# A table for the row-maxima look-ahead of two causal attentions, late expert values, shared PSUM turns and DVE adds in the last rounds

## Chip, cores and metric

One Trainium2 chip, all 8 cores running the same program on their own data. The metric is the device time of the slowest core in microseconds (us). The five engines of a core are TensorE (PE), VectorE (DVE), ScalarE (ACT), GpSimd (POOL) and SyncE (SP, which only issues DMAs here). Each engine takes its own instructions strictly in order and waits for others on semaphores.

## What is computed

The kernel is a two-layer block (a scan layer, then a causal attention with expert values, then a plain causal attention, then a small attention with a mixture of experts). The change touches the two causal attentions, which are, for a sequence of 1024 rows and 128 features:

```python
# L0 ffn: causal attention, 8 heads of 64, one of 8 experts per row and head
gates = sigmoid((x @ w_gate).reshape(b, n, HEADS, EXPERTS).transpose(0, 2, 1, 3))
gm = one_hot(argmax(gates, -1), EXPERTS) * gates
values = einsum('bhne,ehdk,bnd->bhnk', gm, value_experts, x)
attn = softmax(where(causal_mask, min, einsum('bhid,bhjd->bhij', q * SCALE, k)))
out = einsum('bhij,bhjk->bhik', attn, values)
out = einsum('bhne,ehkd,bhnk->bhnd', gm, output_experts, out).sum(axis=1)

# L1 attn: causal attention, 16 heads of 64
weights = softmax(where(causal, Q @ K.T * scale, -inf))
y = einsum('bhmv,hdv->bmd', weights @ V, P_o)
```

## The kernel before

I call the first of them the MoE attention and the second the plain attention. One class, `Attention`, and one set of builder functions (`att_pe`, `att_act`, `att_pool`, `att_dve`) write both; `moe` tells them apart. Heads go in pairs. The MoE attention has 4 rounds of two heads, the plain one 8.

**One round** has 16 slots, u = 0 to 15. Slot u belongs to key block j = u // 2 (128 keys) and head h = u % 2. `scores(u)` on PE writes keys x queries of head h into banks 2 and 3 (head 0) or 4 and 5 (head 1); the width is 1024 - 128j queries, so slots get shorter. ACT takes the exponential (e0 to e15, L1528) into one of two buffers `Pq` per head, POOL adds it to `acc` for the softmax sum (a0 to a15, L1597 for j = 0 and L1601), and `weighted(j)` on PE (L1384) multiplies it with the values into banks 0 and 1, after every odd slot from 3 on. scores(u) waits for e(u-2), e(u) waits for weighted(j-2) and a(u-4). At the end ACT copies the sums out (`o`, L1538). The `tail` of a round stands in slot 1 of the next: PE sums `acc` over keys (L1395, after a15 and `o`), ACT takes Ln and Exp (L1508, L1513), DVE multiplies (`n`, L1692). POOL's a0 of the next round waits for the PE part of that tail.

**The look-ahead.** The exponential needs the maximum of each query's row. So during round r the kernel computes for the two heads of round r+1: `qk` (keys and queries in three-part products, L644 to L646, two banks; ACT copies L1491 and L1492; DVE remainders L1657 and L1660), `twice` and `dup` (ACT, L1500 and L1502), 12 tiles of scores per head `(i, f)` (PE L1349 with a mask L1352; DVE maximum L1674), `M` (L1634), `last` (a transpose on PE, L1318; DVE writes `R`, L1637), and the values. In the MoE attention each head has 8 value steps V0 to V7: PE three matmuls (L644 to L646) for all experts, DVE multiplies with the gates (L1683), and then DVE adds the experts up for even steps (L1643), POOL in three adds for odd ones (L1580, L1582, L1584). In the plain attention one V per head is 8 fp32 matmuls of 64 columns (L1344, 16 records) and an ACT copy (L1496).

**What sets the order.** `plan` deals the items into slots by counts: head 0 has qk in slot 0, its items in slots 3 to 7 (four per slot in the MoE attention, two to four in the plain one) and `last` in slot 8; head 1 has qk in slot 8, its items in slots 9 to 14 (three or four each; 9 to 13 in the plain one) and `last` in slot 15. A slot has three parts: before the scores, after them, and after `weighted`. Head 0's items take turns in banks 6 and 7, head 1's in 6, 7, 2 and 4 (2 and 4 are not needed by the scores from slot 8 on); a PE item waits until DVE has read the item that last had its bank. The look-ahead for round 0 is done by itself before it, head 0 and head 1 in turn, every V among them; I call it the opening. In the MoE opening PE also turns the gates (`turn_pe`, L1745 and L1748, banks 6 and 7) and ACT copies them (`turn_act`, L1757).

In round 0 the exponentials overwrite the buffer `vtmp1` of head 1's products, so e0 waits for V7 of both heads.

## Time and profile before

| | us |
|---|---|
| median of 3 runs (1443.9 to 1445.74) | 1445.39 |
| the profiled run | 1442.35 |
| its span on the slowest core | 1440.6 |
| MoE opening, to the first exponential | 480.0 to 538.2 |
| MoE rounds 0 to 2, each with look-ahead | 56.1, 55.5, 58.0 |
| MoE round 3, without look-ahead | 25.2 |
| plain opening, to the first exponential | 836.0 to 870.6 |
| plain rounds 0 to 6, each with look-ahead | 41.3, 42.6, 41.4, 41.6, 41.2, 41.1, 41.1 |
| plain round 7, without look-ahead | 25.1 |

Over the whole span PE is busy 85%, DVE 61%, ACT 46% and POOL 43%. A round is counted from its first exponential to that of the next one. "Busy" of PE counts matmuls from issue to the modelled end, and neighbours overlap, so the start-to-start distance of matmuls is the better measure of what PE needs. A number in square brackets at the end of a timeline row is how long the engine sat idle before it and what released it.

### The profile page before, as it was taken

The page shows a single profiled execution, that of the slowest core. Times are in us where ns is not written, and L with a number is a line of the kernel's source. Part 1 is how long each engine was busy: PE and PEld are TensorE (multiplying, and loading weights), DVE is VectorE, ACT ScalarE, POOL GpSimd, SP SyncE. Part 2 cuts the span into 40 slices and gives each one's busy share as a digit, 9 for nine tenths or more (in the row PEclk, how much of TensorE's full clock was granted, in tenths as well). Part 3 has the DMA queues.
Part 4 walks back from the last instruction along what each step waited for, and adds up shares of the span by engine and source line. Part 5 has one row for each costly group of instructions (what it writes and reads, how often), then busy time and mean ns, then how long its engine had stood idle before and what let it go on. Part 6 is the DMA issues. An engine that isn't in the chain of part 4 may idle for free.

```text
span 1440.6 us, 20879 instructions; the slowest of 8 cores (1431.8 to 1440.6 us)
## 1 busy us (share of the span) xinstructions
PE 1221.7 (85%) x6136; PEld 703.4 (49%) x6136; DVE 879.0 (61%) x1334; ACT 665.7 (46%) x889; POOL 613.9 (43%) x509
## 2 busy tenths in 40 slices
PE   5779999999997468888889978999999987788867
PEld 2567776767664344544533345555555543122223
DVE  4877878778883776776524464555555523677322
ACT  4347475666653414334410044455555542267723
POOL 8645555565552437666530005555455572000000
PEclk8668899999999699899979988899999998689969
DMA  5000000000000100100000000000000001000000
GB/s 162 13 2 2 3 2 4 2 4 3 3 3 7 32 19 1 48 1 1 1 1 30 11 15 7 6 7 7 7 7 1 1 22 51 0 1 1 1 1 7
DMA packets 8747, 17.80 MB, mean 12 GB/s; under 512 B 3200, under 2 KB 5120, under 8 KB 8096
## 3 DMA queue, kind: packets, MB, share of 16 engines
q1 hardware_dynamic: 8640, 16.47, 3.9%
q8 instruction: 55, 0.90, 0.3%
q14 instruction: 52, 0.43, 0.1%
HBM read 15.81 MB, written 0.66 MB: 11 GB/s over the span
## 4 chain that ended last, share of the span: by engine, by line
PE 62%; DVE 14%; issue 12%; ACT 11%; DVEq 0%; DMA 0%; ACTq 0%; POOL 0%; POOLq 0%
PE PS L1384 7%; PE PS L1349 5%; PE PS L1441 4%; PE PS L1367 4%; PE PS L1368 3%; PE PS L723 3%; PE PS L644 2%; PE PS L1894 2%; PE PS L646 2%; PE PS L645 2%; DVE arena L1674 2%; PE PS L1916 2%; PE PS L1395 2%; PE PS L760 2%; PE PS L1880 2%
## 5 line engine op out<-in xcount | busy, mean ns | idle before, releaser
L1601 POOL TENSOR_TENSOR arena<-arena 128x896 f32<-128x896 f32 (+6 forms) x168 | 215.3, 1296 | 112.3 <-ACT arena L1528 111.6
L1528 ACT ACTIVATE arena<-PS 128x1024 f32<-128x1024 f32 (+3 forms) x192 | 124.8, 650 | 275.5 <-PE PS L1368 149.8
L1674 DVE TENSOR_REDUCE arena<-PS 128x1 f32<-128x512 f32 (+3 forms) x288 | 150.2, 551 | 115.8 <-PE PS L1352 102.6
L1349 PE MATMUL PS<-KA,QA 128*128 128x512 f32 (+3 forms) x288 | 114.8, 433 | 49.4 <-DVE arena L1674 20.1
L1367 PE MATMUL PS<-QA,KA 128*128 128x512 f32 (+3 forms) x288 | 120.8, 420 | 7.4 <-DVE QB L1637 5.3
L1384 PE MATMUL PS<-arena 128*64 128x512 f32 (+3 forms) x576 | 119.6, 530 | 1.5 <-ACT arena L1528 1.5
L1349 PEld LDWEIGHTS PS<-KA,QA 128*128 128x128 f32 x288 | 59.2, 210 | 106.7 <-issue 103.2
L1597 POOL TENSOR_TENSOR arena<-arena,one_col 128x1024 f32<-128x1024 f32 x24 | 45.0, 1894 | 148.2 <-ACT arena L1528 86.7
L1368 PE MATMUL PS<-QB,KB 72*128 72x512 f32 (+3 forms) x288 | 103.7, 361 | 0.0
L2029 DVE TENSOR_REDUCE arena<-PS 128x1 f32<-128x512 f32 x128 | 82.5, 685 | 27.5 <-PE PS L1894 26.8
L1843 POOL TENSOR_TENSOR arena<-arena 128x512 f32<-128x512 f32 x4 | 5.1, 1272 | 171.9 <-ACT arena L1965 171.9
L1075 DVE TENSOR_TENSOR arena<-PS,arena 128x512 f32<-128x512 f32 x64 | 44.1, 689 | 55.7 <-PE PS L723 45.0
L723 PE MATMUL PS<-arena 128*128 128x256 f32 x256 | 73.9, 414 | 4.6 <-ACT arena L908 2.5
L1984 ACT ACTIVATE arena<-PS 128x1024 f32<-128x1024 f32 x64 | 64.4, 1024 | 26.9 <-PE PS L1905 26.8
L1367 PEld LDWEIGHTS PS<-QA,KA 128*128 128x128 f32 x288 | 59.6, 207 | 30.1 <-issue 27.8
L898 ACT ACTIVATE arena<-PS 128x512 f32<-128x512 f32 x64 | 38.2, 596 | 74.8 <-PE PS L711 64.8
L1717 DVE TENSOR_TENSOR arena<-arena,PS 128x1024 f32<-128x1024 f32 x36 | 43.6, 1221 | 46.0 <-PE PS L1430 38.0
L1441 PE MATMUL PS<-arena 128*128 128x512 f32 x128 | 65.2, 634 | 4.2 <-DVE arena L1717 4.2
L1692 DVE TENSOR_TENSOR arena<-arena 128x1024 f32<-128x1024 f32 x12 | 25.2, 2101 | 62.9 <-ACT arena L1513 62.9
L1894 PE MATMUL PS<-arena,scan_w 64*128 64x512 bf16 x128 | 47.5, 429 | 17.7 <-DVE arena L2029 17.5
L1087 DVE SCALAR_TENSOR_TENSOR arena<-arena,PS 64x64 f32<-64x64 f32 x192 | 53.8, 280 | 13.0 <-PE PS L735 1.8
L556 POOL TENSOR_TENSOR arena<-arena 128x1024 f32<-128x1024 f32 x16 | 38.0, 2372 | 52.7 <-DVE arena L1054 52.7
(346 smaller groups left out, 2897.3 us busy)
## 6 DMA issues: line engine op xcount, KB each, us to landing
scan_w<-in_proj SPq DMA_DIRECT2D x3, 1024.0 KB, 13.6
arena<-in_moe_v SPq DMA_DIRECT2D x4, 512.0 KB, 5.5
arena<-in_moe_out SPq DMA_DIRECT2D x4, 512.0 KB, 5.3
scan_w<-in_ffn_experts SPq DMA_DIRECT2D x1, 2048.0 KB, 11.1
scan_w<-in_scan_out SPq DMA_DIRECT2D x1, 1024.0 KB, 18.8
arena<-in_att_qk SPq DMA_DIRECT2D x8, 128.0 KB, 2.1
arena<-in_mod SPq DMA_DIRECT2D x1, 768.0 KB, 7.6
xT<-in_x SPq DMA_DIRECT2D x1, 512.0 KB, 4.9
```

Of the source, the lines that this page charges most:

```text
L723: last = mm(bank(5)[:, 2 * P * k:2 * P * k + 2 * P], Bro[par][:, P * c:P * c + P], Cblk[:, c].rearrange("n h t -> n (h t)"), start=True, s ...
L1349: last = mm(B[:, 0:k1 - k0], QA[:, par, h, P * i:P * i + P], KA[:, par, h, k0:k1], start=True, stop=not diag, skip_group_check=True)
L1367: mm(o, KA[:, par, h, P * j:P * j + P], QA[:, par, h, q0:q1], start=True, stop=False, skip_group_check=True)
L1368: last = mm(o, KB[0:KR, par, h, P * j:P * j + P], QB[0:KR, par, h, q0:q1], start=False, stop=not diag, skip_group_check=True)
L1384: last = mm(bank(i)[64 * h:64 * h + 64, q0 - HALF * i:q1 - HALF * i], V1[:, par, j, h, :], Pq[:, j % 2, h, q0:q1], start=(j == 0), stop=(j ...
L1441: last = mm(bank(i), wo_e[:, r % 2, e, :], v2(masked[:, e % 2, :])[i], start=(n == 2), stop=(n == NOUT), skip_group_check=True)
L1528: act.activation(Pq[:, j % 2, h, P * j:T], bank(2 + 2 * h, 2)[:, P * j:T], ACT.Exp).then_inc(*S.s_act.step(f"e{u}"))
L1601: pool.tensor_tensor(acc[:, h, P * j:T], acc[:, h, P * j:T], Pq[:, j % 2, h, P * j:T], ALU.add).then_inc(*S.s_pool.step(f"a{u}"))
L1674: dve.tensor_reduce(dst, B[:, 0:n], AX.X, ALU.max).then_inc(*S.m_dve.step(name))
L1894: mm(bank(6 + h), Qs[g][a][row, P * i:P * i + P], v2(Ks[g][a])[f][row], start=True, stop=True, tile_position=(64 * h, 0)).then_inc(*fm_pe. ...
L1984: act.activation(P4[:, k % 2, 2 * a:2 * a + 2].rearrange("p a t -> p (a t)"), bank(2 + 2 * a, 2), ACT.Exp).then_inc(*fa_act.step(f"e{u}"))
L2029: dve.tensor_reduce(mhalf[:, 2 * a + h, f, i:i + 1], bank(6 + h), AX.X, ALU.max).then_inc(*fm_dve.step(f"x{a}{n}{h}"))
```

## The change

- Two tables, `SLOTS` (rounds) and `OPENING`, name each look-ahead step with its slot, part and order. A step marked "-" belongs to the round that is running, not to the next. `plan`, `first_plan`, `pair_items` and `plan_act` are gone; ACT and DVE take the steps of a slot in table order.
- MoE values: V2, V3, V4, V6 of head 0 and V2, V6 of head 1 are made in slots 1 to 7 of their own round. `weighted(j)` waits for the values of block j only. In the opening, V7 of both heads and V4 of head 1 come after the last `last`.
- Banks: `bank_turns` gives each step the bank (6 or 7; from slot 8 on also 2 and 4; in the opening any of the eight) that was taken longest ago, and the wait for whoever held it.
- The last round of each attention: the adds of odd slots (head 1) go to DVE (`add`, a copy for j = 0), POOL keeps head 0.
- Plain attention: V0 and V1 are now key blocks 0 to 3 and 4 to 7 of both heads, 4 fp32 matmuls of 128 columns each instead of 8 of 64.
- DVE reads the gates in place; the copy `gmp` (L1652) is gone.
- Weights for round p+2 are rounded by ACT in slot 12 (was 6), POOL's part follows in slot 13 (was 8). SP loads the weights of round r only after the values of round r-2 are done too.
- The gates' turn comes after V11 in the opening (was after the ninth step) and waits for the two banks alone.

```diff
+        SLOTS = {
+            True: (
+                " |  | qk1 qk0 twice0",
+                " | V10 V00 x010 twice1 | x020 V60-",
+                " | x000 V21- | ",
+                " | V20- x030 | x040 V30-",
+                " | V40- | x041",
+                " |  | x060 V50",
+                "dup0 |  | x050",
+                "x061 | x051 V61- x070 | V70",
+                " | x100 x071 x110 x130 | V11 V01 x120",
+                " | x140 | ",
+                " | V31 | V41 x151",
+                " |  | x150 V51 last0 x161",
+                " |  | x171",
+                " |  | x160 x170",
+                " |  | dup1 x141",
+                " | V71 | last1",
+            ),
+            False: (
+                " | qk0 twice0 | ",
+                " |  | V0",
+                " | x030 | ",
+                " | x040 x010 | x000",
+                " | qk1 | ",
+                " | twice1 | ",
+                " |  | dup0 x020",
+                "x041 | x050 | ",
+                "x170 x051 x060 |  | ",
+                " | x061 x100 V1 x140 x120 x160 | x150",
+                "x110 | x071 | ",
+                " | x070 | x130 last0 x171",
+                " |  | ",
+                " | dup1 | x151",
+                " |  | x141 x161",
+                " |  | last1",
+            ),
+        }
+        OPENING = {
+            True: (
+                "V01 qk1 qk0 dup1 V00 V11 turn0 x100 x110 x000 x030 x010 V10 x150 x041 x120 "
+                "x020 V31 twice1 x151 x040 dup0 x141 V50 x051 x130 V51 x070 x050 x060 x161 x171 "
+                "x160 x071 x061 x170 x140 last0 twice0 last1 V70 V71 V41 "
+            ),
...
+            for p in range(ROUNDS[moe]):
+                for u in range(2 * NT):
+                    for what, h, r in steps_in(moe, p, u):
+                        if what in ("qk", "last") or is_item(what):
+                            for f in (0, 1) if what == "qk" else (None,):
+                                take((what, h, r, f), p, (6, 7, 2, 4) if u >= NT and what != "last" else (6, 7))
...
+                if moe:
+                    for h in range(2):
+                        pe.wait_ge(*(S.v_pool.upto(f"aV{j}{h}", r) if j % 2 else S.m_dve.upto(f"sumV{j}{h}", r)))
+                elif j % 4 == 0:
+                    pe.wait_ge(*S.m_act.upto(f"V{j // 4}", r))
...
-                        for c in range(NT):
-                            last = mm(B[:, HD * c:HD * c + HD], hT[:, P * c:P * c + P], wv[:, par, h, 0], start=True, stop=True)
+                        for c in range(4 * h, 4 * h + 4):
+                            last = mm(B[:, P * (c - 4 * h):P * (c - 4 * h) + P].rearrange("t (h k) -> t h k", h=2),
+                                      hT[:, P * c:P * c + P], wv[:, par, :, 0], start=True, stop=True)
...
-                    if u == 6 and p + 2 < S.n:
+                    if u == 12 and p + 2 < S.n:
                         round_weights(act, S, p + 2)
...
+            def add(u, j, r):
+
+                dve.wait_ge(*S.s_act.upto(f"e{u}", r))
+                if j == 0:
+                    dve.wait_ge(*S.t_pe.upto("sum", r - 1))
+                    dve.wait_ge(*S.s_pool.upto("a15", r - 1))
+                    dve.tensor_copy(acc[:, 1], Pq[:, 0, 1]).then_inc(*S.l_dve.step(f"a{u}", r))
+                else:
+                    dve.wait_ge(*S.l_dve.upto(f"a{u - 2}", r))
+                    dve.tensor_tensor(acc[:, 1, P * j:T], acc[:, 1, P * j:T], Pq[:, j % 2, 1, P * j:T], ALU.add
+                                      ).then_inc(*S.l_dve.step(f"a{u}", r))
...
-                    dve.tensor_copy(gmp, pair_gates(p)).then_inc(*S.gmp.step("gmp"))
```

In a token such as x051 the digits are head 0, i = 5, f = 1; in V31 and V0 the last digit is the head (or, in the plain attention, the half).

## Rows read from the trace of the kernel before

**Rows 1.** Work by stretch: PE, PEld, DVE, ACT, POOL busy (instructions), PEclk, DMA, GB/s.
```profile
480.00:538.20 58.20, 34.03 (x138) 22.71 (x138) 49.16 (x69) 10.89 (x16) 23.61 (x30) 0.82 0.04 12
...
594.30:649.80 55.50, 46.89 (x224) 28.07 (x223) 41.16 (x62) 23.17 (x34) 37.15 (x42) 0.96 0.08 24
...
707.80:733.00 25.20, 21.94 (x117) 10.51 (x117) 1.66 (x1) 13.26 (x19) 21.96 (x16) 0.97 0.00 1
...
954.50:995.90 41.40, 38.02 (x208) 22.47 (x207) 22.96 (x37) 23.11 (x35) 22.32 (x17) 0.96 0.02 6
```

**Rows 2.** Waits, 954.5 to 995.9 (plain round 2): us in total, times, longest.
```profile
ACT arena L1528 <- PE PS L1368: 9.5, 6, 3.6
...
ACT arena L1528 <- PE PS L1371: 7.3, 6, 3.2
```

**Rows 3.** Timeline of ACT, same round: start, us, instruction, idle before.
```profile
960.99 0.92 ACT L1528 ACTIVATE arena<-PS 128x896 f32<-128x896 f32 x1
...
966.35 0.81 ACT L1528 ACTIVATE arena<-PS 128x768 f32<-128x768 f32 x1 [2.20 <-PE PS L1368]
...
980.61 0.60 ACT L1528 ACTIVATE arena<-PS 128x512 f32<-128x512 f32 x1 [3.23 <-PE PS L1371]
```

**Rows 4.** Timeline of PE, same round.
```profile
959.68 1.90 PE L1344 MATMUL PS<-arena,hT 128*128 128x64 f32 x16
...
962.64 1.94 PE L1384 MATMUL PS<-arena 128*64 128x512 f32 x8
...
968.39 0.47 PE L1349 MATMUL PS<-KA,QA 128*128 128x512 f32 x1 [1.94 <-DVE arena L1674]
...
970.21 3.25 PE L1384 MATMUL PS<-arena 128*64 128x384 f32 x8
```

**Rows 5.** Groups by line and shape, 594.3 to 649.8 (MoE round 1): busy, mean ns, idle before.
```profile
L1683 DVE TENSOR_TENSOR arena<-PS,arena 128x512 f32<-128x512 f32 x16 | 10.9, 682 | 4.0 <-PE PS L646 4.0
L1643 DVE TENSOR_REDUCE arena<-arena 128x64 f32<-128x512 f32 x8 | 8.5, 1063 | 0.2
L1674 DVE TENSOR_REDUCE arena<-PS 128x1 f32<-128x512 f32 x12 | 8.1, 681 | 3.6 <-PE PS L1352 1.8 <-PE PS L1349 1.7
...
L1580 POOL TENSOR_TENSOR arena<-arena 128x256 f32<-128x256 f32 x8 | 6.8, 850 | 4.3 <-DVE arena L1683 4.3
...
L1657 DVE TENSOR_TENSOR KA<-PS,KA 64x512 fp32r<-64x512 f32 x4 | 2.8, 695 | 3.7 <-ACT KA L1491 3.6
...
L1491 ACT ACTIVATE KA<-PS 64x512 fp32r<-64x512 f32 x4 | 2.4, 594 | 0.1
...
L1466 POOL TENSOR_TENSOR wv_lo<-arena,wv_hi 128x1024 fp32r<-128x1024 f32 x1 | 2.3, 2348 | 0.0
...
L1500 ACT ACTIVATE QA<-QA 64x1024 fp32r<-64x1024 f32 x2 | 2.1, 1057 | 0.1
```

**Rows 6.** Timeline of the MoE opening, 500 to 536 us.
```profile
503.29 1.91 PE L1748 MATMUL PS<-ident,arena 128*8 128x128 f32 x16
...
505.30 2.17 ACT L1757 ACTIVATE arena<-PS 64x512 bf16<-64x512 f32 x4 [17.82 <-PE PS L1748]
...
506.20 0.69 DVE L1683 TENSOR_TENSOR arena<-PS,arena 128x512 f32<-128x512 f32 x1 [3.77 <-PE PS L646]
...
533.01 2.35 DVE L1637 TENSOR_TENSOR QB<-PS,neg_delta 8x1024 fp32r<-8x1024 f32 x2 [0.45 <-PE PS L1318]
```

**Rows 7.** Groups of DVE in the MoE opening, 485.0 to 538.2.
```profile
L1652 DVE COPY arena<-arena 128x128 f32<-128x128 f32 x2 | 1.1, 552 | 0.1
```

**Rows 8.** Timeline of ACT in the last plain round.
```profile
1183.70 0.28 ACT L1528 ACTIVATE arena<-PS 128x128 f32<-128x128 f32 x1 [0.67 <-POOL arena L1601]
```

**Rows 9.** Timeline of POOL in the last plain round.
```profile
1167.53 18.25 POOL L1601 TENSOR_TENSOR arena<-arena 128x896 f32<-128x896 f32 x14
```

**Rows 10.** Timeline of DVE, the multiply `n` in plain round 2 and after the last.
```profile
965.41 2.37 DVE L1692 TENSOR_TENSOR arena<-arena 128x1024 f32<-128x1024 f32 x1
...
1192.50 1.23 DVE L1692 TENSOR_TENSOR arena<-arena 128x1024 f32<-128x1024 f32 x1 [23.84 <-ACT arena L1513]
```

More of the change, by code:

```diff
@@ L1235, in pe_names @@
                 def pe_names(todo):
[L1236 to L1237 removed]
+                    return sum([[(f"qk{h}0", r), (f"qk{h}1", r)] if what == "qk" else [(f"last{h}" if what == "last" else item_name(h, what), r)]
+                                for what, h, r in todo if what not in ("dup", "twice", "turn")], [])
```

399 lines of the change are left out of this document (231 added, 168 removed).

## Prediction

> **What bounds the kernel now.** I read the work by stretch first. A plain round with look-ahead takes 41.4 us, and in it DVE is busy 23.0, ACT 23.1 and POOL 22.3 us; a MoE round takes 55.5 us with DVE at 41.2, ACT at 23.2 and POOL at 37.2 [rows 1]. No engine but PE is near its round, and PE's 38.0 and 46.9 us count overlapping matmuls. By start-to-start distance I get about 27 us of PE work in a plain round and 38 in a MoE round: the scores and the look-ahead tiles are about 30,000 columns, the weighted products (two passes each) 18,400, qk 6,100 and the tail 4,100, at 0.22 to 0.24 us per 512 columns [rows 4], plus V. So both kinds of round lose about 14 us to waiting. The waits say where: in the plain round ACT waits 16.8 us for the scores [rows 2], in twelve pieces, such as 2.20 us before e4 and 3.23 before e8, both behind look-ahead on PE [rows 3]. And PE stands in front of those items: it sat idle 1.94 us because the tile that last had the bank was still to be read by DVE, which was in the middle of `n` [rows 4, 10]. Three or four items in one slot on two banks make PE, which takes everything in order, follow DVE item by item, with the next scores queued behind. The wait that ends last in a look-ahead slot is thus DVE's read of a bank. Without look-ahead the bound is another: the last rounds last 25.2 and 25.1 us [rows 1], POOL's last 14 adds stand in one block of 18.25 us [rows 9], and e15, 22.8 us after e0, waits for POOL [rows 8].
>
> **How I cost the rounds.** I walk one steady round through the 16 slots, each engine in its own order with the durations of the rows: a tile 0.06 to 0.3 us on PE; DVE's maximum 0.2 to 0.6 us apart (0.68 long) [rows 5]; an expert value 0.7 us on PE, 0.6 on DVE and 1.07 more for the sum (even), or 1.7 us on POOL (odd); a DVE remainder 0.70, four per qk; an ACT copy 0.59, four per qk, and 1.06 for `twice` and `dup` [rows 5]; `n` 2.4 [rows 10]; scores 1.05 us at 1024 columns down to 0.25; an exponential 1.03 down to 0.28.
>
> **Plain rounds.** Time 0 is the start of e0. In slot 0 ACT does e0, four copies and now `twice` before e1: 1.03 + 2.4 + 1.06 = 4.5, so e1 starts at 4.6. Then e1, Ln and V0's copy put e2 at 7.3 (before 6.4 [rows 3]), and e3, behind the tail's second Exp, at 9.3. From here on the new order gives back: at most three items stand between two scores until slot 7, on banks read long before. PE does scores 3 (to 7.0), x040 and x010 (7.7), `weighted(0)` (9.5), x000 and scores 4 (10.5): e4 at 10.7 (before 11.8 [rows 3]), where POOL's a0 (6.1) is long done; e5 at 13.9 (behind the copies of qk1), e6 15.8, e7 17.5, e8 19.7 (before 26.1 [rows 3]). Slot 9 holds six items and x150 behind `weighted`, but on four banks and with DVE free: DVE reads the ones of slots 8 and 9 from 18.8 to 23.3, PE is at the scores of slot 10 at 23.5, e10 24.1. e12 27.2, e15 29.7, `o` from 30.5 and e0 again at 31.6. Each V now costs PE 8 records; at 0.12 each (128 columns of fp32, [rows 6]) that is 0.95 us instead of the 1.90 of 16 records [rows 4], 1.9 us less a round, most of it already in the walk; I add 0.4. That makes 32.0. The walk has no half-clock stretch: in today's round PE drops after its idle time from 2.4 to 1.2 GHz, and eight matmuls take 3.25 us where eight wider ones take 1.94 [rows 4]; the round's mean clock is 0.96 [rows 1]. I add 1.4 us for one such stretch. **33.4 us against 41.5, seven times: 290.3 to 233.8, -56.5.** V0 and V1 are both in time: `weighted(0)` waits V0's copy at 7.3, when it could start anyway at 7.1, and V1 is made for the next round. POOL is next: a0 waits for the tail's matmuls (4.1), its adds and weight step are 22.3 [rows 1], so a15 would end at 26.4 at the earliest and ends at 30.9 in the walk: hidden.
>
> **MoE rounds 0 to 2.** Slot 0 has qk1 and then qk0 on the same two banks. PE must wait for DVE's remainders of qk1 (at 3.2 and 4.6), the scores of slot 1 follow at 5.4, and ACT, with eight copies and `twice`, starts e1 at only 7.8; x010 waits its `twice` and V00's bank, the tail comes after it, so POOL's a0 is at 10.7 and e2 at 12.8, twice as late as today. DVE, the engine with the most work, is fed all this time. Then e4 19.6, e6 24.9, e8 29.9, e10 35.3, e12 40.2, e15 44.0, `o`, e0 at 46.5. DVE works some 41 us of the 46.5. The moved weight step costs ACT 1.5 and POOL 0.7 + 2.35 us [rows 5]; on POOL it ends at 46.9, just when qk1 of the next round wants it, up to 0.5 us on the path, and SP's load, which now starts after V61 near 27, has until 40 to land. Late values: V20 and V60 are multiplied and summed 10 us ahead of their `weighted`; V30's POOL adds end at 22 where `weighted(3)` comes at 33. If POOL fell back behind them, PE would stop with the scores queued behind it; there are about 10 us before that. With 1.7 for two short half-clock stretches: **48.2 us against 56.5, three times: 169.6 to 144.6, -25.**
>
> **MoE opening.** DVE is the path: 49.2 busy of 58.2 us [rows 1]. Out of the stretch before R1 go six late values and three that come behind `last`: 6 even ones at 1.75 and 3 odd at 0.6, 12.3 us, and the copies `gmp`, 1.1 [rows 7]. In come waits: the turn still takes PE about 4.9 us (3.1 + 1.9, the last 16 matmuls [rows 6]), today DVE idles 3.8 us behind it [rows 6]. Now x110 needs `twice1`, which ACT does after the turn's copies (2.2 + 1.06), and x000 needs `dup0` and `twice0` as well (2.1): DVE idles about 7.7 us. R1 then ends near 526 instead of 535.4 [rows 6]. Behind it e0 waits for V71's adds on POOL and V41's sum: 4.2 us instead of 2.9. **-8.** Cost of the cover gone: were the two `twice` late by another 2 us, that is 2 us.
>
> **Last rounds.** With half the adds on DVE, POOL needs 11 us. The plain one then follows PE: scores and weighted products end e15 at 19.2 instead of 22.8, the tail starts near 21.1 instead of 25.1, **-4**. The price of a DVE add is not in the trace. The nearest row is `n`, two SBUF inputs of 128x1024: 1.23 us with POOL at rest, 2.37 beside POOL's adds, the 1.1 us being a wait of the chain [rows 10]. Lower bound: all seven adds and the copy at the rate of 1.23, 5.5 us beside POOL's 11. Upper bound: each waits for a POOL add, 5.5 + 11 = 16.5 in line from 2.9, end 19.4. I take the upper one, as adds of both engines alternate, and it costs about 0.3 us against PE's end; at worst the round returns to 25. The Trainium skill (SBUF — State Buffer, section "SBUF: two separate sides") has a DVE instruction with two SBUF inputs and a reading GpSimd instruction exclude each other for their whole length; by that rule the gain is the same 4 us, without it 4.9 at most. In the MoE last round six late values put 4.2 us back on PE, which ends e15 at 23.2: **-1** (range -3 to +2).
>
> **Plain opening**: nothing of DVE's 22.5 us goes, `dup` and V are earlier: **-0.5** (0 to -2).
>
> **The sum.** -8 -25 -1 -0.5 -56.5 -4 = -95 from the profiled run's 1442.35: 1347.3. The median of the runs is 3.0 us above that run, so I forecast **1350**. The rest of the kernel is not touched.
>
> **Rivals.**
> (1) *The stall belongs to the item, not to the crowd.* A plain round has 41.5 - 25.1 = 16.4 us of surcharge for its 28 PE items. If a bank costs a round trip PE, DVE, PE wherever an item stands, the rounds stay and only opening, last rounds and the V steps pay: -8 -5 -7 x 1.9 = -26, 1419. For: the 1.94 us idle came with a single item waiting. Against: DVE was held by `n` then, which happens once a round.
> (2) *The rounds reach their busiest engine.* PE's 27 + 1 us in a plain round, DVE's 43 in a MoE round: 7 x 28.5 and 3 x 44 give -91 and -38, with the rest -142, 1303. For: nothing but waiting keeps them from it. Against: the first four slots are a chain on ACT that the table lengthens.
> (3) *Slower, by slot 0.* qk1 ahead of qk0 on two banks costs a MoE round 6.4 us by e2, the plain `twice` 0.9. If the later slots give nothing back, because DVE comes out of slot 0 with a backlog and its in-order queue keeps holding banks, it is 3 x 6.4 + 7 x 0.9 = +25, less 13 for opening and last rounds: +12, 1457. It decides once slots 2 to 15 take over 43 us in a MoE round and 35 in a plain one. For: DVE has 41 us of work in either order. Against: DVE's backlog is empty at slot 5 in the walk, since it idles 14 us today.
> (4) *The table does not bite*, since DVE's own order now follows it and early tiles stand behind late values: no change, 1445.
>
> **Chances.** Forecast 0.66 (1325 to 1390; that takes a MoE round of 46.5 to 53 and a plain one of 32 to 37), (1) 0.14, (2) 0.10, (3) 0.05, (4) 0.05. The range of 8 in 10 is 1322 to 1395: it leaves out (1), most of (2), (3) and (4) only in part of their spread. About 0.2% is what a measurement of this kernel can tell from no change. Faster by more than that: 0.66 + 0.14 + 0.10 = 0.90; within it 0.04 of case (4), slower the rest of (4) and (3), 0.06.
>
> **What the profile after would show.** Right: plain rounds of 32 to 35 us with e1 near 4.6 and e8 near 20; ACT's waits for scores under 8 us a round; MoE rounds of 47 to 50 with e2 near 13 and DVE busy over 83%; the first MoE exponential near 530; `n` still 2.4; DVE adds longer than 1.1 us beside POOL's. Wrong: PE idle behind DVE's reads in slots 2 to 7 as today (rival 1), `weighted` waiting for value sums, qk1 waiting for POOL's weights, or a plain round that ends with POOL (a15 after 31 us).

## The result and the profile after

| | before | after |
|---|---|---|
| median of the runs, us | 1444.7 | 1369.3 |
| profiled run, us | 1442.35 | 1368.31 |
| first MoE exponential | 533.9 | 528.1 |
| MoE rounds 0 to 2 | 169.3 | 146.5 |
| MoE round 3, e0 to e15 | 22.8 | 25.8 |
| from there to the first plain exponential | 140.0 | 138.4 |
| plain rounds 0 to 6 | 290.3 | 247.6 |
| plain round 7, e0 to e15 | 22.8 | 21.0 |
| from there to the end | 256.9 | 255.4 |

The ratio is 0.9475, with a 95% interval of 0.9457 to 0.9494: 5% faster. The stages are medians over the eight cores of the profiled run. The forecast was 1350 with a range of 1322 to 1395. So the direction and the range held, and the size did not: I forecast -95 us and 75 came. The plain rounds alone hold 14 of the missing 20 us.

The kernel's lines have moved: the scores are L1485, L1486 and L1489 now, the tiles L1464 and L1467, `weighted` L1518, the tail L1530, `last` L1426, V L1458, the exponentials L1663, the adds on POOL L1739 and L1743, DVE's maxima L1808, `M` L1773, `n` L1827, the new DVE copy and adds L1844 and L1847.

Some executions of every kernel here run with the cores of one die at a lower granted clock and are several per cent longer; all ratios, medians over the cores and rows come from the others.

Work by stretch of the kernel after, columns as in [rows 1]: stretches as long as MoE round 1, MoE round 3, plain round 2 and plain round 7. They start up to 2 us ahead of the round's first exponential on this core, which changes little in a loop.

```profile
579.10:628.50 49.40, 45.43 (x225) 26.73 (x226) 41.06 (x62) 23.09 (x33) 37.23 (x43) 1.00 0.09 35
...
676.80:703.00 26.20, 25.80 (x127) 13.49 (x128) 20.55 (x20) 12.24 (x16) 13.99 (x13) 1.00 0.00 1
...
911.00:946.40 35.40, 34.44 (x191) 19.82 (x190) 24.45 (x37) 22.79 (x34) 22.99 (x18) 1.00 0.03 7
1088.60:1112.00 23.40, 23.31 (x124) 11.29 (x124) 12.52 (x10) 13.27 (x19) 11.25 (x10) 1.00 0.00 1
```

Three things stand here. In the plain round PE is busy 34.44 of 35.40 us, 97%; in both last rounds 98% and more. The MoE round has PE at 92% and DVE at 83%. And the granted clock is 1.00 in each of these four rounds, where it was 0.96 and 0.97 [rows 1].

What ACT waits for in the plain round, 911 to 946.4, as in [rows 2]:

```profile
ACT arena L1663 <- PE PS L1489: 8.6, 5, 2.7
...
ACT arena L1663 <- PE PS L1486: 1.9, 2, 1.6
```

10.5 us in 7 pieces, where it was 16.8 in twelve. ACT's timeline of the same round, to hold against [rows 3], shows where they lie (e4, e8 with e9, e10, e12; e0 starts at 912.96):

```profile
924.18 0.81 ACT L1663 ACTIVATE arena<-PS 128x768 f32<-128x768 f32 x1 [1.56 <-PE PS L1486]
...
933.88 1.20 ACT L1663 ACTIVATE arena<-PS 128x512 f32<-128x512 f32 x2 [2.39 <-PE PS L1489]
...
939.00 0.49 ACT L1663 ACTIVATE arena<-PS 128x384 f32<-128x384 f32 x1 [2.60 <-PE PS L1489]
...
943.07 0.38 ACT L1663 ACTIVATE arena<-PS 128x256 f32<-128x256 f32 x1 [2.73 <-PE PS L1489]
```

e4 starts at 11.2, e8 at 20.9, e10 at 26.0 and e12 at 30.1 after e0; the walk had 10.7, 19.7, 24.1 and 27.2. The walk is 0.5 us ahead of the kernel at e4 and 2.9 at e12. PE's timeline of that round says what PE did meanwhile:

```profile
922.69 0.33 PE L1464 MATMUL PS<-KA,QA 128*128 128x128 f32 x1
...
923.26 0.48 PE L1485 MATMUL PS<-QA,KA 128*128 128x512 f32 x1
923.58 0.39 PE L1486 MATMUL PS<-QB,KB 72*128 72x512 f32 x1
923.81 0.39 PE L643 MATMUL PS<-h_hi,wqk_hi 128*128 128x512 f32 x1
924.04 0.40 PE L644 MATMUL PS<-h_lo,wqk_hi 128*128 128x512 f32 x1
...
934.60 1.11 PE L1458 MATMUL PS<-arena,hT 128*128 128x128 f32 x8
...
941.82 0.27 PE L1426 MATMUL PS<-ident,arena 128*8 128x128 f32 x1 [0.38 <-DVE arena L1773]
```

Where matmuls follow each other plainly the distance is 0.23 us for 512 columns (923.81 to 924.04), the price I had used for all of them. But L1485, which comes behind the short mask matmul, holds PE for 0.32 (923.26 to 923.58), a tile of 128 columns for about 0.17 and its mask 0.04. I added up every start-to-start distance of this round, less the idle times in brackets: scores 11.6 us, tiles 7.1, `weighted` 9.0, qk 2.8, tail 1.9, V 1.8, `last` 0.3, together 34.4, and 0.96 us idle. That is the busy column of the window, 34.44. So the busy time of a stretch counts each moment once; what overlaps is only the sum of the durations printed in single rows.

With this reading the round before and the round after can be compared. What PE waited for in plain round 2 of the kernel before (954.5 to 995.9; L1674 is DVE's maximum of a tile, L1500 ACT's `twice`, L1634 `M`), and in this one (911 to 946.4; L1773 is `M`, L1795 DVE's remainder of qk):

```profile
PE PS L1349 <- DVE arena L1674: 1.9, 1, 1.9
PE PS L1349 <- ACT QA L1500: 0.8, 1, 0.8
PE PS L1318 <- DVE arena L1634: 0.6, 1, 0.6
```

```profile
PE PS L1426 <- DVE arena L1773: 0.9, 3, 0.4
PE PS L1464 <- DVE QB L1795: 0.3, 1, 0.3
```

PE idled 3.4 of 41.4 us before and idles 1.0 of 35.4 now (the first of the three waits for `M` began before the window). So of the 6.0 us that a plain round became shorter, 2.4 are waiting and 3.6 are busy time. Of these, 1.9 are V's matmuls (3.7 us before, 1.8 now). The other 1.7 fit the clock: the old round has one stretch at half of the full clock, at 1.2 GHz, which starts 2 us behind the 1.94 us of idling, and half of its 3.4 us is extra:

```profile
970.30:973.60 3.30, 3.30 (x9) 0.89 (x9) 0.69 (x1) 1.36 (x2) 1.80 (x1) 0.50 0.00 0
```

In MoE round 1 PE's idle time went from 8.6 us (55.5 less 46.89 [rows 1]) to 4.0. The longest waits before (594.3 to 649.8) and what is left now (579.1 to 628.5):

```profile
PE PS L1349 <- DVE arena L1674: 2.3, 2, 1.8
PE PS L1318 <- DVE arena L1634: 2.3, 1, 2.3
```

```profile
PE PS L643 <- DVE QB L1795: 3.0, 3, 1.7
```

### The profile page after: what moved, and what is told of

It is laid out like the page before. It is cut to its first block, busy times and chain, and to the rows that moved or that the text cites. A ratio compares the mean times of both kernels' runs of the same rounds, so it can differ in the third digit from the quotient of the medians.

```text
span 1366.8 us, 20986 instructions; the slowest of 8 cores (1361.7 to 1366.8 us)
## 1 busy us (share of the span) xinstructions
PE 1165.7 (85%) x6008; PEld 664.2 (49%) x6008; DVE 906.1 (66%) x1346; ACT 662.8 (48%) x889; POOL 597.8 (44%) x493
## 4 chain that ended last, share of the span: by engine, by line
PE 56%; DVE 17%; ACT 14%; issue 11%; POOL 1%; DVEq 1%; ACTq 0%; POOLq 0%
PE PS L1518 6%; PE PS L1573 5%; PE PS L1464 4%; PE PS L1485 4%; PE PS L1486 3%; DVE arena L1808 2%; PE PS L2046 2%; PE PS L2068 2%; PE PS L643 2%; PE PS L2032 2%; PE PS L1530 2%; DVE arena L2181 2%; PE PS L722 2%; PE PS L645 2%; PE PS L644 2%
## 5 line engine op out<-in xcount | busy, mean ns | idle before, releaser
L1743 POOL TENSOR_TENSOR arena<-arena 128x896 f32<-128x896 f32 (+6 forms) x154 | 201.1, 1321 | 60.9 <-ACT arena L1663 60.2
L1663 ACT ACTIVATE arena<-PS 128x1024 f32<-128x1024 f32 (+3 forms) x192 | 124.5, 650 | 196.6 <-PE PS L1489 97.3
L1808 DVE TENSOR_REDUCE arena<-PS 128x1 f32<-128x512 f32 (+3 forms) x288 | 150.6, 552 | 71.9 <-PE PS L1467 40.7
L1485 PE MATMUL PS<-QA,KA 128*128 128x512 f32 (+3 forms) x288 | 118.7, 413 | 2.7 <-DVE QB L1776 2.5
L1518 PE MATMUL PS<-arena 128*64 128x512 f32 (+3 forms) x576 | 114.0, 502 | 0.5 <-issue 0.3
L1464 PE MATMUL PS<-KA,QA 128*128 128x512 f32 (+3 forms) x288 | 101.8, 403 | 9.9 <-ACT QA L1634 7.1
L1739 POOL TENSOR_TENSOR arena<-arena,one_col 128x1024 f32<-128x1024 f32 x22 | 41.3, 1893 | 151.2 <-ACT arena L1663 88.3
L1486 PE MATMUL PS<-QB,KB 72*128 72x512 f32 (+3 forms) x288 | 100.7, 351 | 0.0
L1464 PEld LDWEIGHTS PS<-KA,QA 128*128 128x128 f32 x288 | 54.4, 198 | 56.9 <-issue 52.8
L722 PE MATMUL PS<-arena 128*128 128x256 f32 x256 | 70.8, 399 | 7.2 <-ACT arena L907 4.2
L1485 PEld LDWEIGHTS PS<-QA,KA 128*128 128x128 f32 x288 | 57.5, 200 | 25.1 <-issue 23.1
L1486 PEld LDWEIGHTS PS<-QB,KB 72*128 72x128 f32 x288 | 55.8, 194 | 2.3
## 6 DMA issues: line engine op xcount, KB each, us to landing
scan_w<-in_ffn_experts SPq DMA_DIRECT2D x1, 2048.0 KB, 11.2
scan_w<-in_scan_out SPq DMA_DIRECT2D x1, 1024.0 KB, 18.7
```

The lines of the kernel that those rows point to most:

```text
L722: last = mm(bank(5)[:, 2 * P * k:2 * P * k + 2 * P], Bro[par][:, P * c:P * c + P], Cblk[:, c].rearrange("n h t -> n (h t)"), start=True, s ...
L1464: last = mm(B[:, 0:k1 - k0], QA[:, par, h, P * i:P * i + P], KA[:, par, h, k0:k1], start=True, stop=not diag, skip_group_check=True)
L1485: mm(o, KA[:, par, h, P * j:P * j + P], QA[:, par, h, q0:q1], start=True, stop=False, skip_group_check=True)
L1486: last = mm(o, KB[0:KR, par, h, P * j:P * j + P], QB[0:KR, par, h, q0:q1], start=False, stop=not diag, skip_group_check=True)
L1518: last = mm(bank(i)[64 * h:64 * h + 64, q0 - HALF * i:q1 - HALF * i], V1[:, par, j, h, :], Pq[:, j % 2, h, q0:q1], start=(j == 0), stop=(j ...
L1663: act.activation(Pq[:, j % 2, h, P * j:T], bank(2 + 2 * h, 2)[:, P * j:T], ACT.Exp).then_inc(*S.s_act.step(f"e{u}"))
```

## The experiments

Each kernel is the changed one with one edit. "Plain rounds" are the seven with look-ahead, "MoE rounds" the three; stages are medians over the cores. The changed kernel is called the kernel after. No experiment puts back the old order of the MoE rounds, so for their 22.8 us the waits above are all the evidence.

### 1. Undo the plain table's order

```diff
-                " | qk0 twice0 | ",
-                " |  | V0",
-                " | x030 | ",
-                " | x040 x010 | x000",
-                " | qk1 | ",
...
+                " | qk0 | ",
+                " |  | twice0",
+                " |  | ",
+                "V0 | x000 | x010",
+                "x020 |  | x030",
+                "x040 | x041 x050 | x051 dup0",
...
+                "qk1 | last0 | twice1",
+                " |  | V1",
+                "x100 | x110 | x120",
...
```

> The changed kernel with the order of before in the plain attention alone (slots and opening; head 0 in slots 0 to 8, head 1 in 8 to 15, its qk in slot 8), V0 and V1 still by halves, banks still by age. Theory A, it is the spread over the slots that shortened the plain rounds from 41.5 to 35.4 us: the plain rounds go back to 39 to 41 us (V by halves keeps up to 1.9), so +25 to +40 us on the changed kernel's 1369. Theory B, it is the banks taken by age and the cheaper V: the rounds stay within 1 us of 35.4, +0 to +7 us.

Measured: 1420.35 us, ratio to the kernel before 0.9858 (0.9823 to 0.9893). The plain rounds take 299.8 us instead of 247.6, which is more than the most I had expected. One of them by stretch, on the slowest core, and PE's longest idle times in it:

```profile
922.26:966.61 44.35, 39.28 (x192) 22.62 (x191) 23.49 (x37) 23.11 (x35) 22.52 (x17) 0.88 0.02 5
```

```profile
936.11 0.57 PE L1464 MATMUL PS<-KA,QA 128*128 128x512 f32 x1 [2.18 <-DVE arena L1808]
...
952.47 0.30 PE L1464 MATMUL PS<-KA,QA 128*128 128x128 f32 x1 [1.67 <-ACT QA L1634]
```

Bank turns by age, the cheaper V and the later weight step stay in this kernel. Over the seven rounds it is still 9.5 us slower than the kernel before; by the medians, rounds 1 to 6 take 42.8 to 44.3 us, where they took 41.1 to 42.6. So without the new order the rest gains nothing. With it the two extra banks are worth 4 us a round (experiment 2) and the cheaper V 1.4 (experiment 9).

The 52 us are 7.5 a round, and 9.0 in the round shown, in two parts. PE idles 5.1 us instead of 1.0: 2.2 behind DVE's read of a tile (first row), 1.7 behind ACT's `twice` (second row), and 0.6 each behind ACT's copy of V and behind `M`. And its busy time is 39.3 instead of 34.4 us for the same 192 matmuls, because the clock is back at 1.2 GHz for part of the round, once behind each of the two long idle times. At a mean of 0.88 that part is 2 x 0.12 x 44.35 = 10.6 us, and half of it, 5.3, is surcharge by this estimate. On core 1 the same idle time goes with a mean clock of 0.92 and a round of 42.9 us.

### 2. Two banks for all of the plain items

```diff
-take((what, h, r, f), p, (6, 7, 2, 4) if u >= NT and what != "last" else (6, 7))
+take((what, h, r, f), p, (6, 7) if not moe else (6, 7, 2, 4) if u >= NT and what != "last" else (6, 7))
```

> The changed kernel, but the plain rounds take banks 6 and 7 alone, also from slot 8 on, where six items stand behind one another in slot 9. Theory A (the order does it, four banks are needed for the crowd of slots 8 to 11): +1.5 to +3 us in each of the seven rounds, +10 to +21 us. Theory C (from slot 8 on PE is the bound, not the read of a bank): under +0.5 us a round, at most +4 us.

Measured: 1401.17 us, 0.9709 (0.9675 to 0.9743); plain rounds 275.2, each 39.3 to 39.7 from the second on, so +3.9 a round, which is more than the most I had expected.

```profile
887.16:926.49 39.33, 35.62 (x192) 20.25 (x191) 24.57 (x37) 22.80 (x34) 23.03 (x17) 1.00 0.02 6
```

```profile
907.79 0.47 PE L1464 MATMUL PS<-KA,QA 128*128 128x512 f32 x1 [0.75 <-DVE arena L1808]
...
910.61 1.13 PE L1458 MATMUL PS<-arena,hT 128*128 128x128 f32 x8 [0.73 <-DVE arena L1808]
```

The delay arises in slots 8 to 11, which hold 16 steps: e8 comes at 21.9 (20.9 with four banks), e10 at 28.8 (26.0), e12 at 33.7 (30.1). There PE follows DVE's reads again, 2.4 us in pieces of 0.2 to 0.75 us; its idle time is 3.7 us in all, and the clock stays at 1.00. The crowd that the table puts into these slots depends on the two extra banks. The plain rounds make 28 of the 32 us by which the median is longer; the profiled run has most of the rest in a MoE round of two cores (53.7 us instead of 48.9), which this edit does not touch.

### 3. Less work for PE in the tiles

The plain tiles are made with at most 256 columns where they have no diagonal, and all without the mask, so the maxima are not the right ones; DVE reads as many columns as before.

```diff
-                    last = mm(B[:, 0:k1 - k0], QA[:, par, h, P * i:P * i + P], KA[:, par, h, k0:k1], start=True, stop=not diag,
+                    w = k1 - k0 if moe or diag else HALF // 2
+                    last = mm(B[:, 0:w], QA[:, par, h, P * i:P * i + P], KA[:, par, h, k0:k0 + w], start=True, stop=not (moe and diag),
...
-                    if diag:
+                    if moe and diag:
```

> The changed kernel; in the plain attention the look-ahead tiles leave out their 16 mask matmuls a round, and the 8 tiles of 512 columns off the diagonal compute only 256 (the maxima are then not the reference's); DVE reads as many columns as before. That is 8 x 0.11 + 16 x 0.05 = 1.7 us of PE a round by start-to-start distance. Theory C (PE bounds the plain round from slot 8 on): the round shortens by 1 to 1.7 us, -7 to -12 us in all. Theory D (DVE's reads bound it): under 0.4 us a round, 0 to -3 us.

Measured: 1353.95 us, 0.9392 (0.9367 to 0.9417); plain rounds 234.2, each 33.6 instead of 35.4.

```profile
908.28:941.92 33.64, 32.08 (x176) 18.85 (x175) 24.39 (x37) 22.88 (x35) 23.01 (x17) 1.00 0.02 7
```

PE's busy time fell by 2.36 us (34.44 to 32.08) and the round by 1.8. The rest went into idle time, 1.55 us instead of 0.96. In the kernel after, a microsecond taken from PE is worth about 0.75 us of the round. By the medians the rounds gain 1.9 us, a little more than the 1 to 1.7 expected.

### 4. Less work for DVE in the tiles

The same tiles, made in full by PE, but DVE reads at most 256 columns of each.

```diff
-                    n = min(HALF, P * i + P - HALF * f)
+                    n = min(HALF if moe else HALF // 2, P * i + P - HALF * f)
```

> The changed kernel; in the plain attention DVE takes the maximum over at most 256 columns of each look-ahead tile (so the maxima are not the reference's), PE computes all of them. That takes 3.7 us of DVE out of a round. Theory C (PE is the bound from slot 8 on): under 0.6 us a round, 0 to -4 us. Theory D (DVE's reads): -1.5 to -3 us a round, -10 to -20 us.

Measured: 1362.6 us, 0.9451 (0.9429 to 0.9473); plain rounds 243.6, each 34.8.

```profile
909.35:944.12 34.77, 34.21 (x192) 19.66 (x191) 20.25 (x37) 22.81 (x34) 23.00 (x17) 1.00 0.02 6
```

DVE gives up 4.2 us of work (24.45 to 20.25) and the round gains 0.6. e10 and e11 stay where they were (26.0, 26.9); e12 comes at 29.5 instead of 30.1. 0.4 us of the gain are what PE waited behind DVE: 0.56 us idle are left of 0.96. Experiments 3 and 4 together settle the bound: it is PE, with DVE's maxima a fraction of a microsecond behind at one place, the `M` of experiment 8.

### 5. All MoE values ahead of their round again

```diff
-                " | V10 V00 x010 twice1 | x020 V60-",
-                " | x000 V21- | ",
+                " | V10 V00 x010 twice1 | x020 V60",
+                " | x000 V21 | ",
...
-                "x160 x071 x061 x170 x140 last0 twice0 last1 V70 V71 V41 "
...
+                "x050 x060 x161 x171 x160 x071 x061 x170 x140 V20 V21 V40 V41 V30 "
+                "V60 V61 V70 V71 last0 twice0 last1 "
```

> The changed kernel with the six late values of the MoE attention made for the next round in the same slots, and all sixteen in the opening (nine of them at its end, before the two last steps). Theory A, late values pay in the opening alone: the opening grows by 10 to 13 us of DVE work (first MoE exponential near 541 instead of 530), rounds 0 to 2 stay within 1 us, and the last MoE round, free of 4.2 us of PE work, ends e15 near 21 instead of 25.8: +5 to +9 us on 1369. Theory B, they also ease the rounds, since V20, V60 and V21 are not behind the next round's: rounds longer by 1 us or more, +9 to +14 us.

Measured: ratio 0.9557 (0.9528 to 0.9586), against 0.9475. The first exponential comes at 540.9 us instead of 528.1, the MoE rounds take 148.1 instead of 146.5, and round 3 ends its e15 at 21.1 instead of 25.8. The late values thus bring 12.8 us in the opening and cost 4.7 in the last round, where PE is the bound and their six times 0.7 us come on top. The 1.6 us in the rounds are not shown to be theirs: two cores of this run take 145.8 us, and two cores of the kernel after take 147.9, with their third round at a mean clock of 0.97.

### 6. Last rounds: all adds on POOL again

```diff
-                    if h == 0 or r < S.n - 1:
+                    if True:
...
-                    if u % 2 and r == S.n - 1:
+                    if False:
```

> The changed kernel with all adds of the last rounds on POOL, as before. The DVE adds are undone. Theory A (each last round is bound by POOL without them): the plain last round ends e15 at 22.8 instead of 21.0 and its last add 2 us behind it, +3 to +4 us; in the MoE last round DVE's adds stand between late values that PE and the weighted products wait for, so there POOL's adds cost nothing or even give back up to 2 us. Sum +1 to +4 us. Theory B (the two engines exclude each other fully, so moving adds is worth nothing): within 1 us.

Measured: 1371.11 us, 0.9516 (0.9489 to 0.9542). In plain round 7 POOL's 14 adds are one block as in [rows 9]:

```profile
1097.18 18.27 POOL L1743 TENSOR_TENSOR arena<-arena 128x896 f32<-128x896 f32 x14
```

e15 moves from 21.0 to 23.2 and the way from there to the end from 255.4 to 257.0. By the stages the DVE adds are worth 2.2 + 1.6 = 3.8 us there. The second part is better read up to the last `n`, since what follows has nothing to do with the adds and varies by up to 3 us between kernels: from e15 to the end of that `n` it is 7.8 us in the kernel after, 9.7 here and 10.0 in the kernel before. In MoE round 3 they are worth nothing: without them e15 comes 0.5 us earlier (25.3).

### 7. MoE: qk1 away from slot 0

```diff
-                " |  | qk1 qk0 twice0",
-                " | V10 V00 x010 twice1 | x020 V60-",
+                " |  | qk0 twice0",
+                " | V10 V00 x010 | x020 V60-",
...
-                " | V40- | x041",
+                " | V40- | x041 qk1",
...
-                "dup0 |  | x050",
+                "dup0 twice1 |  | x050",
```

> The changed kernel with qk1 of the MoE rounds moved from slot 0 to the end of slot 4 and its doubling to slot 6. Theory A (slot 0 with both qk is dear for the exponentials but feeds DVE, the fullest engine): e2 comes at 7 to 10 instead of 13.8 us, and the round ends at about the same time or later, 48 to 52 us, because DVE has less to do early: 0 to +9 us. Theory B (slot 0 is a stall that nothing gives back): the MoE rounds shorten to 44 to 47 us, -6 to -15 us.

Measured: ratio 0.9554 (0.9493 to 0.9615); MoE rounds 150.5 instead of 146.5, so +1.3 each, although e2 now comes at 10.2 to 11.5 us instead of 13.4 to 14.0. But cores 4 and 7 take 146.4 and 146.5 us for the three rounds, as in the kernel after. MoE round 1 on core 1 and on core 4:

```profile
583.00:633.80 50.80, 46.74 (x223) 28.18 (x223) 40.84 (x61) 23.22 (x33) 37.45 (x44) 0.97 0.10 35
```

```profile
576.50:625.90 49.40, 45.29 (x222) 26.81 (x223) 40.92 (x61) 23.05 (x33) 37.25 (x43) 1.00 0.10 35
```

PE idles 4.1 us on both, 1.8 of it in one piece behind DVE's multiply of a value, whose bank the next product needs. On core 1 the clock falls to 1.2 GHz when PE goes on behind this piece, and on core 4 it does not; that is the whole difference of 1.4 us. So the early delay that rival (3) rested on is real, and without it the round is no shorter: PE waits for the same 4 us elsewhere. The 4 us that this kernel loses by the medians are the clock's. Why it falls on six cores and not on two, behind the same wait, stays open.

### 8. Plain: last0 one slot later

DVE's `M` for head 0, a merge of 4 numbers a row, is a step of DVE that PE waited for in every plain round (0.38 us before L1426 at 941.82, in the timeline above).

```diff
-                " | x070 | x130 last0 x171",
-                " |  | ",
+                " | x070 | x130 x171",
+                " |  | last0",
```

> The changed kernel with the plain attention's last0 moved from slot 11, where PE stands before it until DVE has merged the maxima, to the end of slot 12; x171 stays in slot 11. Theory A (that wait is on PE's path): 0.4 to 0.8 us less a round, -3 to -6 us. Theory B (it only shifts to the next wait): within 1 us.

Measured: 1362.44 us, 0.9458 (0.9434 to 0.9481); plain rounds 242.9, each 34.7, so -0.7. DVE in the kernel after (first fence) and in this one (second), around `M` of both heads:

```profile
938.23 2.50 DVE L1808 TENSOR_REDUCE arena<-PS 128x1 f32<-128x512 f32 x4 [0.44 <-PE PS L1464]
940.83 0.84 DVE L1773 TENSOR_TENSOR arena<-arena 128x4 f32<-128x4 f32 x1
```

```profile
938.95 0.85 DVE L1773 TENSOR_TENSOR arena<-arena 128x4 f32<-128x4 f32 x1
...
943.47 0.16 DVE L1773 TENSOR_TENSOR arena<-arena 128x4 f32<-128x4 f32 x1
```

and POOL in the kernel after:

```profile
939.70 1.96 POOL L1743 TENSOR_TENSOR arena<-arena 128x384 f32<-128x384 f32 x2 [2.51 <-ACT arena L1663]
```

`M` of head 0 ends at 941.67 and POOL's second add at 941.66, and on this core the two ends lie within 0.02 us of each other in all seven rounds: the merge is stretched to the end of the add. The `M` of head 1 in the experiment's kernel (943.47), issued when POOL's add is all but done, takes 0.16 us. There `M` of head 0 still lasts 0.85 us, but no score stands behind it on PE now. PE's idle time is 0.51 us a round and its busy time 34.23 of 34.74.

### 9. Plain values per head again, 64 columns

```diff
-                        for c in range(4 * h, 4 * h + 4):
-                            last = mm(B[:, P * (c - 4 * h):P * (c - 4 * h) + P].rearrange("t (h k) -> t h k", h=2),
-                                      hT[:, P * c:P * c + P], wv[:, par, :, 0], start=True, stop=True)
+                        for c in range(NT):
+                            last = mm(B[:, HD * c:HD * c + HD], hT[:, P * c:P * c + P], wv[:, par, h, 0], start=True, stop=True)
```

ACT's copies follow this shape, and `weighted(0)` waits for both V.

> The changed kernel with the plain attention's values per head again (16 matmul records of 64 columns for each V instead of 8 of 128; same slots). By the rows of before a V takes 1.9 us of PE instead of 0.95. Theory A (PE is the bound in all of the plain round): +1.9 us a round, +13 us. Theory A2 (PE is the bound from slot 8 on alone, so V1 in slot 9 counts and V0 in slot 1, beside the chain on ACT, does not): +0.9 to +1.1 us a round, +6 to +8 us. Theory B (PE is not the bound): under +0.3 us a round.

Measured: 1381.98 us, 0.9579 (0.9566 to 0.9592). The plain rounds take 257.4 instead of 247.6, +1.4 each, where the matmuls themselves are 1.8 us longer (3.6 against 1.8): with PE at 97% most of it shows. What no theory had is the plain opening: from ACT's first instruction of it to the first exponential it takes 41.5 us instead of 35.8. PE's V steps there, in this kernel and in the kernel after:

```profile
824.36 3.62 PE L1458 MATMUL PS<-arena,hT 128*128 128x64 f32 x16
...
830.47 3.62 PE L1458 MATMUL PS<-arena,hT 128*128 128x64 f32 x16
```

```profile
825.76 1.97 PE L1458 MATMUL PS<-arena,hT 128*128 128x128 f32 x8
...
828.96 1.11 PE L1458 MATMUL PS<-arena,hT 128*128 128x128 f32 x8
```

Sixteen records take 3.62 us here where they took 1.90 at full clock [rows 4], so PE was at 1.2 GHz for both. Eight records take 1.97 and then 1.11, so in the kernel after the second V already has 2.4 GHz. Both steps are 4.2 us longer together, and they stand in PE's queue ahead of most tiles. I had expected V in the opening to cost nothing of note.

### 10. The price of a DVE add without POOL

POOL's own adds of the last rounds are cut to a single column, so that DVE's run beside an almost idle POOL.

```diff
-                    pool.tensor_tensor(acc[:, h, P * j:T], acc[:, h, P * j:T], Pq[:, j % 2, h, P * j:T], ALU.add
+                    end = P * j + 1 if r == S.n - 1 else T
+                    pool.tensor_tensor(acc[:, h, P * j:end], acc[:, h, P * j:end], Pq[:, j % 2, h, P * j:end], ALU.add
```

> The changed kernel; in the last round of each attention POOL's adds for key blocks 1 to 7 take one column instead of the whole width (the softmax sums of the last pair are wrong). DVE's adds are untouched. Theory A (the two engines keep each other from SBUF, so a DVE add beside a POOL add is a wait plus its own work): DVE's add of 128x896 takes about 1.1 us, of 128x768 0.95 instead of 1.70 and 2.13, of 128x640 0.8 instead of 1.50 and 1.83; the copy beside a0 stays at 2.4. e15 of the plain last round stays at 21.0 us, since PE sets it. Theory B (DVE's adds are slow by themselves): the durations stay.

Measured: 1368.16 us in one run. DVE's timeline in plain round 7, of the kernel after and of this one:

```profile
1097.63 1.38 DVE L1847 TENSOR_TENSOR arena<-arena 128x896 f32<-128x896 f32 x1 [1.53 <-ACT arena L1663]
...
1100.49 2.13 DVE L1847 TENSOR_TENSOR arena<-arena 128x768 f32<-128x768 f32 x1 [0.36 <-ACT arena L1663]
1103.77 1.50 DVE L1847 TENSOR_TENSOR arena<-arena 128x640 f32<-128x640 f32 x1 [1.14 <-ACT arena L1663]
```

```profile
1098.03 1.09 DVE L1848 TENSOR_TENSOR arena<-arena 128x896 f32<-128x896 f32 x1 [1.53 <-ACT arena L1663]
...
1100.89 0.96 DVE L1848 TENSOR_TENSOR arena<-arena 128x768 f32<-128x768 f32 x1 [0.64 <-ACT arena L1663]
1104.16 0.83 DVE L1848 TENSOR_TENSOR arena<-arena 128x640 f32<-128x640 f32 x1 [2.31 <-ACT arena L1663]
```

The add of 768 columns shows how the excess arises. POOL's own add of that round:

```profile
1099.68 2.13 POOL L1743 TENSOR_TENSOR arena<-arena 128x768 f32<-128x768 f32 x1 [1.63 <-ACT arena L1663]
```

It ends at 1101.81. DVE's, issued at 1100.49, ends at 1102.62, which is 0.81 us later, less than the 0.96 that it needs alone: it began when POOL was all but done. So DVE waits for the rest of POOL's add and then runs at its own speed. The Trainium skill (SBUF — State Buffer, section "SBUF: two separate sides") says that of a DVE instruction with two SBUF inputs and a GpSimd instruction that reads SBUF the later one is held back for the whole of the other's instruction; the trace agrees, with DVE's add ending 0.81 us behind POOL's. The end of the round does not move (e15 at 21.2 and 21.0), as PE sets it.

### 11 and 12. A combination

Experiments 6 and 8 point to a better kernel: `last0` later, DVE adds in the plain last round only (11); and the same with `twice0` back in slot 1 (12).

```diff
-                    if h == 0 or r < S.n - 1:
+                    if moe or h == 0 or r < S.n - 1:
...
-                    if u % 2 and r == S.n - 1:
+                    if not moe and u % 2 and r == S.n - 1:
```

> The changed kernel with two edits: the plain attention's last0 at the end of slot 12, and the last MoE round's adds all on POOL (the plain one's stay shared). From the runs before: -4.7 us for the first (0.7 us in each of seven rounds), -0.5 us or less for the second. So 1363 to 1365 us if they add up, ratio to the kernel before about 0.944 to 0.946.

> As the combined kernel, and the plain attention's twice0 goes back from slot 0 to slot 1, behind e1, Ln and before V0's copy. Theory A (PE is the bound from slot 4 on, ACT's chain at the start is covered): e1 comes at 3.4 instead of 4.7, e2 within 0.3 of 7.0, the round within 0.3 us: 0 to 2 us. Theory B (the first slots are a chain on ACT that goes through to the end): up to 1 us less a round, -3 to -7 us against the combined kernel.

Measured: 1361.83 us, 0.9439 (0.9426 to 0.9452), and 1361.5 us, 0.9439 (0.9426 to 0.9451). The first has plain rounds of 242.8 and MoE round 3 at 25.2. Against the changed kernel's 0.9475 (0.9457 to 0.9494) that is about 0.4% less. With `twice0` in slot 1, e1 starts at 3.4 instead of 4.7 and e4 at 11.8 instead of 11.2, and the plain rounds take 244.0: nothing is won, since PE has the same work in either.

## Why the forecast was right in direction and short in size

**The stall to be removed: right in kind, several times too large.** I said that three or four items in one slot on two banks make PE follow DVE. Experiment 1 puts the old order back and costs 52 us; experiment 2 puts the two banks back and costs 28. Rival (1), by which the stall belongs to each item wherever it stands, falls with both, and with 35.4 us a round. Rival (4) falls with experiment 1. But the prediction had "about 14 us" of waiting in each plain round, and PE waited 3.4, of which 1.9 were behind DVE's read; ACT's `twice` and `M` made the rest. The other gains of a round, 1.9 us of V and 1.7 of clock, are not that stall, though the clock fell behind its longest piece.

**The length of the plain rounds: wrong, and this is the step that failed.** I forecast 33.4 us and it is 35.4, seven times. The step reads: "PE's 38.0 and 46.9 us count overlapping matmuls. By start-to-start distance I get about 27 us of PE work in a plain round". The busy column does not count overlap twice; it is the time that PE really has something in hand. The walk priced score and tile columns at the 0.22 to 0.24 us of an undisturbed row of 512, 13.5 us for 30,000; they take 18.7, since most of them are short or come behind a mask. The sum also falls short of its own terms: its 58,600 columns are 26.3 us at 0.23, and two V of 1.9 make that 30 for the round before, not 27; and the MoE round's 55.5 less 38 is 17.5, not about 14. The row that I dismissed had the answer: 38.02, less 1.9 for V, less the surcharge of a half-clock stretch (a mean clock of 0.96 over 41.4 us is 3.3 us at 1.2 GHz, half of it, 1.7, extra) is 34.4, and 34.44 was measured. With 1 us of waiting that is the round.

**Rival (2) had the mechanism.** "The rounds reach their busiest engine" is what plain rounds do, but at 34.4 and not at my 28.5 us. Experiments 3 and 4 show it: 2.4 us less for PE gives 1.8, 4.2 us less for DVE gives 0.6.

**The half-clock allowance: wrong.** I added 1.4 us to each plain round and 1.7 to each MoE round. On the slowest core the clock is 1.00 in all the rounds with look-ahead but the first of each attention, which begin in what is left of the opening (0.96 and 0.95); two other cores have 0.97 in MoE round 2, which takes them 49.6 us instead of 48.2. Taken with the PE work, the walk itself was 3.4 us short (32.0 against 35.4), and the allowance hid 1.4 of it.

**The smallest merge: missed.** The walk gave `M` no time. It takes 0.85 us beside a POOL add, and the scores of slot 12 stood behind it: 0.7 us a round (experiment 8). I had thought of the wait behind POOL for the big adds and not for an instruction of four elements with two SBUF inputs.

**MoE rounds: nearly right.** 48.9, 49.4 and 48.2 us against 48.2, with e1 at 8.2 to 8.5 (7.8), e2 at 13.4 to 14.0 (12.8), e4 near 20.7 (19.6), e15 at 45.4 to 46.3 (44.0). The walk without the allowance had 46.5, so it was 1.7 to 2.9 us short here too, and the 1.7 us for a half-clock that did not come hid most of it, which is luck. DVE is busy 83%, PE 92%, so PE is nearer to the round than DVE, which I had named as the engine with the most work. Rival (3)'s dear slot 0 is there, and taking it away gains nothing (experiment 7).

**MoE last round: wrong.** I gave it -1; e15 came 3.0 us later, of which 1.6 came back by the first plain exponential. The walk ended it at 23.2 with six values, 4.2 us, on PE. PE's busy time was 21.94 there [rows 1], so with them 26.1, less what the full clock gives back; 25.80 of 26.2 us were measured. It is the same error as in the plain rounds. The DVE adds, meant to keep POOL off the path, bring nothing there (experiment 6).

**Openings: right.** -8 was forecast; on the core of [rows 1] the first exponential moved from 538.3 to 530.2, by the medians over the cores it moved 5.8. It comes from the late values (experiment 5, 12.8 us) less what DVE now waits for: the turn and `twice`, which I had at 7.7 us. DVE's timeline on that core has 9.15 there, and `R` ends at 525.6, where I had 526:

```profile
505.97 0.29 DVE L1808 TENSOR_REDUCE arena<-PS 128x1 f32<-128x128 f32 x1 [9.15 <-PE PS L1467]
...
523.29 2.35 DVE L1776 TENSOR_TENSOR QB<-PS,neg_delta 8x1024 fp32r<-8x1024 f32 x2
```

For the plain opening -0.5 was forecast: from ACT's first instruction of it to the first exponential it took 36.2 us before (834.43 to 870.62) and takes 35.8 now (805.15 to 840.92, the same core).

**Plain last round: right.** -4 was forecast, -3.3 came (1.8 up to e15, 1.5 behind it), and experiment 6 gives 3.8 for the adds alone (4.2 if read up to the last `n`). e15 is at 21.0 where the walk had 19.2, again PE's price. The upper bound that I took for DVE's adds was too high but of the right kind: the add of 768 columns takes 2.13 us beside POOL and 0.96 alone.

**The signs in the profile.** Plain rounds of 35.4 us and 10.5 us of ACT's waits lie outside the 32 to 35 and under 8 that I had named, and `n` takes 2.94 us, not 2.4. The MoE rounds, their e2, DVE's share there, the first MoE exponential and DVE adds over 1.1 us came as said.

In sum, by the medians over the cores: of 22 us missed, 13.8 are the plain rounds, 2.2 the MoE rounds, 2.9 the MoE last round with what follows it, 2.2 the opening and 0.7 the last round. That the total stayed in the range is in part luck: the waiting to be won was far smaller than I thought, and the clock, of which the walk expected nothing, and the cheaper V made up for it.

## What to carry to other kernels

When waits are taken out of a loop, its floor is the busy column of its busiest engine for exactly that stretch, less the work removed and less the half-clock surcharge. Here that gave 34.4 us for the plain round, where pricing every matmul at the rate of the best row gave 28. For MoE round 1 the same sum gives 46.89 - 2.2 = 44.7, and PE's busy time is 45.4, so it is good to a few per cent; it says nothing of the waits that stay (4.0 us there). So before planning to remove a wait, subtract the busy column from the stretch: what is left is all the waiting of that engine, and the busy column still holds what a fallen clock adds.

A crowded slot needs banks: seven steps in slot 9 and sixteen in slots 8 to 11 run well on four banks and cost 4 us a round on two. Keep the small steps that the critical engine waits for, however small, away from the other engine that excludes them. Once an engine is at 97%, most of what is added to it shows (1.4 of 1.8 us in experiment 9, all of the late values in the MoE last round). And look at every core before giving a difference to the order of the work: in experiment 7 it was the clock on six of eight.

## What the runs showed of the hardware that I had not expected

- A DVE instruction of four elements with two SBUF inputs takes 0.85 us beside a POOL add and 0.16 alone; `n`, 2.37 before [rows 10], takes 2.94 in the plain rounds now. A DVE copy of 128x1024 in SBUF, issued together with POOL's a0 of 1.89 us, takes 2.42.
- The clock answered to the order of the work, with the same matmuls: mean 1.00 in a round of the kernel after, 0.88 in one of experiment 1, where the fallen clock costs 5 us a round, as much as the idle time itself. It fell behind single idle times of 1.7 to 2.2 us; experiment 2, with 3.7 us of idle time in pieces of 0.75 us at most, stays at 1.00. But the 1.8 us piece of experiment 7 was followed by a fall on core 1 and by none on core 4, so the length of one wait does not decide it alone.
- In the plain opening V costs 3.62 us in sixteen records at 1.2 GHz, and 1.97 in eight, most of it at that clock, and 1.11 for the second V, at 2.4 GHz. So fewer, wider matmuls saved 1.65 us of a V there and 0.9 in the rounds.
